# Head scores from two fp16 parts, even and odd heads in the two halves of the partitions, row scores read in pairs

**Trace summary.** The page is one execution under the profiler, slowest core; times in us unless marked ns, Lnnn a source line. Parts: engine busy times, 40 slices in busy tenths (PEclk is TensorE's granted clock), DMA queues, the critical chain, the costliest instruction groups (busy, mean ns, idle before and its releaser), DMA issues.

```text
span 1498.2 us, 23297 instructions
## 1 busy us (share of the span) xinstructions
PE 1390.4 (93%) x8981; PEld 812.7 (54%) x9010; DVE 1030.7 (69%) x1826; ACT 593.2 (40%) x925; POOL 276.4 (18%) x495
## 2 busy tenths in 40 slices
PE   4899899899999999999699999999999999999998
PEld 1344333333333333333476767777767777777776
DVE  9987678778787878788476884753547535475363
ACT  4567355556555556567254311122111221112210
POOL 5014061625343343611000000000000000000000
PEclk9999889999999999999799999999999999999999
DMA  5012213333335244233464411100011000010000
GB/s 179 6 33 78 69 63 104 116 107 106 112 100 144 97 115 124 100 89 128 149 206 131 136 59 43 44 29 1 1 41 47 29 1 2 32 54 29 1 1 28
DMA packets 68584, 109.88 MB, mean 73 GB/s; under 512 B 13424, under 2 KB 38136, under 8 KB 68456
## 3 DMA queue, kind: packets, MB, share of 16 engines
q1 hardware_dynamic: 67447, 107.96, 23.2%
q0 software_dynamic: 1024, 0.40, 0.1%
HBM read 86.59 MB, written 21.35 MB: 72 GB/s over the span
## 4 chain that ended last, share of the span: by engine, by line
PE 37%; DVE 8%; DMA 2%; issue 1%; ACT 1%; POOL 1%; POOLq 0%; DVEq 0%; SPq 0%; ACTq 0%
PE double L1658 13%; PE double L1672 10%; PE double L1684 5%; PE double L1737 3%; PE double L1705 2%; PE double L1694 2%; PE double L1724 1%; DVE stats L1845 1%; PE double L1642 1%; DVE f1w L1950 1%; DMA x_early<-scr_x 1%; DVE hid L1892 1%; DVE gate L1890 1%; DVE x_early L1861 1%; DMA out_x<-x_early 1%
## 5 line engine op out<-in xcount | busy, mean ns | idle before, releaser
L1246 DVE TENSOR_REDUCE nmx<-level 128x1 f32<-128x512 f32 x512 | 320.2, 684 | 68.0 <-PE level L875 67.7
L967 ACT ACTIVATE prob<-level 128x512 f32<-128x512 f32 x512 | 267.7, 593 | 130.3 <-PE level L884 129.7
L875 PE MATMUL level<-Ks,Qs 105*128 105x512 bf16 x512 | 201.2, 395 | 18.0 <-DVE nmx L1246 16.7
L1770 ACT ACTIVATE th<-double 128x512 f32<-128x512 f32 x96 | 53.9, 562 | 386.7 <-PE double L1658 214.4
L884 PE MATMUL level<-Qs,Ks 108*128 108x512 bf16 x512 | 195.0, 386 | 0.7 <-ACT prob L967 0.7
L1658 PE MATMUL double<-x_parts,f0w 128*128 128x256 f16 x1408 | 157.8, 275 | 1.7 <-PEq L513 1.6
L1658 PE MATMUL double<-x_parts,f1w 128*128 128x256 f16 x1408 | 155.0, 273 | 0.0
L366 PE MATMUL level<-prob,x_parts 128*128 128x448 bf16 (+1 forms) x527 | 120.4, 383 | 32.5 <-ACT prob L318 15.0
L1658 PEld LDWEIGHTS double<-x_parts,f0w 128*128 128x128 bf16 x1408 | 139.0, 99 | 20.9 <-issue 2.4
L1658 PEld LDWEIGHTS double<-x_parts,f1w 128*128 128x128 bf16 x1408 | 137.6, 98 | 17.9 <-issue 0.3
L1831 POOL TENSOR_TENSOR rstd<-meanvar,halfpow 128x2 f32<-128x2 f32 x22 | 15.2, 691 | 688.2 <-DVE meanvar L1851 688.2
(11 more groups left out here) (207 smaller groups left out, 1897.8 us busy)
## 6 DMA issues: line engine op xcount, KB each, us to landing
scr_q<-splits SPq DMA_DIRECT2D x16, 384.0 KB, 10.0
scr_k<-splits SPq DMA_DIRECT2D x16, 384.0 KB, 3.5
Qs<-scr_q SPq DMA_DIRECT2D x32, 192.0 KB
Ks<-scr_k SPq DMA_DIRECT2D x32, 192.0 KB
hid<-in_f1w1t SPq DMA_DIRECT2D x8, 704.0 KB, 6.0
hid<-in_f1w2t SPq DMA_DIRECT2D x8, 704.0 KB, 4.1
inputs<-in_x SPq DMA_DIRECT2D x8, 512.0 KB, 14.6
inputs<-in_ctx SPq DMA_DIRECT2D x8, 512.0 KB, 16.4
```

Of the source, the lines that this page charges most:

```text
L875: nc.tensor.matmul(pA[n % 3], Qs[0:MAX_ROW, g, j, P * tt:P * (tt + 1)], Ks[0:MAX_ROW, g, j, :], start=True, stop=True).then_inc(s["a_pe"], 1)
L967: nc.scalar.activation(prob[:, c, j, :], pB[(64 * b + 16 * g + 4 * c + j) % 3], ACT.Exp).then_inc(s["exp_done"], 1)
L1246: nc.vector.tensor_reduce(nmx[:, g % 2, u // 4, u % 4:u % 4 + 1], pA[(64 * b + 16 * g + u) % 3], AX.X, ALU.max, negate=True).then_inc(s["m ...
L1770: y = nc.scalar.activation(th[:, 0:m, :], src[:, 0:m, 0:S], ACT.Tanh, scale=0.5 / XS)
```

**Starting point.**

- time, median of 3 runs: 1504.19 us (1499.56 to 1505.08)
- profiled execution: its own time, its span: 1500.98 us, 1498.2 us
- PE busy: 1390.4 us (93%)
- DVE busy: 1030.7 us (69%)
- ACT busy: 593.2 us (40%)
- POOL busy: 276.4 us (18%)

**Task.**

```python
q = jnp.einsum('oc,bct->bot', Wq, layernorm(x)) + bq[None, :, None]
k = jnp.einsum('oc,bcs->bos', Wk, ctx) + bk[None, :, None]
v = jnp.einsum('oc,bcs->bos', Wv, ctx) + bv[None, :, None]
q = q.reshape(8, 16, 16, 512)                       # k, v alike: heads of 16 channels
dot = jnp.einsum('bhdt,bhds->bhts', q, k) / math.sqrt(16)
mask = target_mask[:, :, :, None] * source_mask[:, :, None, :]
dot = mask * dot - (1.0 - mask) * 1.0e6
amap = softmax(dot, axis=-1) * mask
out = jnp.einsum('bhts,bhds->bhdt', amap, v)        # + x, then FFN, attention 2, FFN 2
```

**Patch.**

- q and k are scaled by a power of two and split into two fp16 parts instead of three bf16 parts; a stack then has 48 rows (three products of parts), 9 for the mask and 2 for the maximum. Even heads stand in partitions 0 to 58, odd heads in 64 to 122.
- The four matmuls of a half step come in the order column (lower half), row (upper), row (lower), column (upper), and values come at the end of the second half step.
- Two row scores go into two neighbouring banks and one instruction of DVE reads both; there are two such pairs of banks. Column scores have two banks instead of three.
- The scales need a bound on q and k: the weights and biases are searched for their largest magnitude, and ACT sums the magnitudes of the whole context (8 x 512 KB, loaded a second time) while the levels of the quantisation are made; a chain of small DVE instructions makes the scales from that. The context's peak per sequence is no longer taken on DVE.
- The context has two buffers, and the first q, k and v come one unit later.

```diff
-Q_PART = [0, 0, 0, 1, 1, 2]
-K_PART = [0, 1, 2, 0, 1, 0]
-MASK_ROW = len(Q_PART) * HD
...
+HALF = 64
+MASK_ROW = 3 * HD
...
 MAX_ROW = MASK_ROW + MASK_ROWS
-STACK = MAX_ROW + 3
...
+MASK_BY = 2.0 ** 5
+MAX_BY = 2.0 ** 15
...
         scales_round(0)
+        yield "first scales"
         peaks_round(1)
         scales_round(1)
...
-        xin, cx = inputs[:, 0], inputs[:, 1]
+        xin = inputs[:, 0]
+        cx_other = sb("cx_other", [P, SK, D], F32)
+        cx = [inputs[:, 1], cx_other[:]]
...
-        qr = splits[:, 2 * D:3 * D]
-        qp = [splits[:, 3 * D + 3 * D // 2 * i:3 * D + 3 * D // 2 * (i + 1)].bitcast(BF16).rearrange("p (r t) -> p r t", r=3)
-              for i in range(2)]
-        Qs = sb("Qs", [STACK, NG, G, D], BF16)
-        Ks = sb("Ks", [STACK, NG, G, D], BF16)
+        qp = [splits[:, D * (2 + i):D * (3 + i)].bitcast(FP16).rearrange("p (r t) -> p r t", r=2) for i in range(2)]
+        qb = [splits[:, D * (2 + i):D * (3 + i)].bitcast(BF16).rearrange("p (r t) -> p r t", r=2) for i in range(2)]
+        stacks = sb("stacks", [P, 2, NG * D], F32)
+        Qs, Ks = (stacks[:, i].bitcast(FP16).rearrange("p (g s t) -> p g s t", g=NG, s=2) for i in range(2))
+        Qb, Kb = (stacks[:, i].bitcast(BF16).rearrange("p (g s t) -> p g s t", g=NG, s=2) for i in range(2))
...
-        nmx = sb("nmx", [P, 2, G, DK], F32)
-        nmr = sb("nmr", [P, G, DK], F32)
-        nmp = sb("nmp", [P, 3, G, DK], BF16)
-        nrow = [sb(f"nrow{i}", [3 * G, D], BF16) for i in range(2)]
+        nmx = sb("nmx", [P, 2, 2, 2, DK], F32)
+        nmp = sb("nmp", [P, 2, 2, 2, DK], FP16)
+        nrow = [sb(f"nrow{i}", [2 * G, D], FP16) for i in range(2)]
...
-        level = [W["level"][i][:, c, :] for i in range(2) for c in range(3)]
-        pA, pB = level[0:3], level[3:6]
+        pA = [W["level"][i][:, 0:2, :] for i in range(2)]
+        pB = [W["level"][i][:, 2, :] for i in range(2)]
...
-        FIRST = {3: ("mask", 0, 0), 5: ("q", 0, 0), 6: ("k", 0, 0), 7: ("q", 1, 0), 8: ("k", 1, 0), 9: ("v", 0, 0),
-                 10: ("v", 1, 0)}
+        FIRST = {3: ("mask", 0, 0), 4: ("htop", 0, 0), 5: ("hspread", 0, 0), 6: ("q", 0, 0), 7: ("k", 0, 0), 8: ("q", 1, 0),
+                 9: ("k", 1, 0), 10: ("v", 0, 0), 11: ("v", 1, 0)}
...
+        def row_unit(u):
...
+            j = u % 4 ^ 1
+            return j % 2, j // 2, u // 4
...
             def load_ctx(b):
-                wait(sp, s["v_pe"], 2 * b)
-                wait(sp, s["cx_topped"], b)
-                sp.dma_start(cx[:], c_t[b]).then_inc(s["cx_in"], 16)
+                wait(sp, s["v_pe"], 2 * (b - 1))
+                sp.dma_start(cx[b % 2], c_t[b]).then_inc(cx_in[b % 2], 16)
...
                 for n, to in enumerate((dram["q"], dram["k"])):
                     sp.wait_ge(s["q_pool"], 4 * b + 2 * ot + n + 1)
-                    sp.dma_start(to[b, :, P * ot:P * (ot + 1), :].rearrange("r p t -> p r t"),
-                                 qp[n][:]).then_inc(q_out[n], 16)
+                    to = to[b, :, P * ot:P * (ot + 1), :].rearrange("r p t -> p r t")
+                    high = to[:, 0:3:2, :] if n else to[:, 0:2, :]
+                    sp.dma_start(high, qb[n][:, 0:1, :].broadcast_to([P, 2, D])).then_inc(q_out[n], 16)
+                    sp.dma_start(to[:, 2 - n, :], qb[n][:, 1, :]).then_inc(q_out[n], 16)
...
-                r = 0
-                for m in (3, 2, 1):
-                    rows = slice(HD * r, HD * (r + m))
-                    of = slice(4 * HD * g, 4 * HD * (g + 1))
-                    part = dram["q"][b, Q_PART[r], of, :].rearrange("(d h) t -> d (h t)", d=HD)
-                    parts = dram["k"][b, 0:m, of, :].rearrange("r (d h) t -> r d (h t)", d=HD)
-                    sp.dma_start(Qs[rows, g, :, :].rearrange("p h t -> p (h t)"),
-                                 part.unsqueeze(0).broadcast_to([m, HD, G * D])).then_inc(filled[g], 16)
-                    sp.dma_start(Ks[rows, g, :, :].rearrange("p h t -> p (h t)"), parts).then_inc(filled[g], 16)
-                    r += m
-                rq, rk = dram["rowq"][b], dram["rowk"][b]
-                sp.dma_start(Qs[MASK_ROW:MAX_ROW, g, :, :],
-                             rq.unsqueeze(1).broadcast_to([MASK_ROWS, G, D])).then_inc(filled[g], 16)
-                sp.dma_start(Ks[MASK_ROW:STACK, g, :, :],
-                             rk.unsqueeze(1).broadcast_to([MASK_ROWS + 3, G, D])).then_inc(filled[g], 16)
+                of = slice(4 * HD * g, 4 * HD * (g + 1))
+                for h in range(2):
+                    at = HALF * h
+                    for to, src in ((Qb, dram["q"]), (Kb, dram["k"])):
+                        parts = src[b, :, of, :].rearrange("r (d s h) t -> h r d s t", s=2, h=2)[h]
+                        sp.dma_start(to[at:at + MASK_ROW, g, :, :], parts).then_inc(filled[g], 16)
+                    rq, rk = dram["rowq"][b], dram["rowk"][b, 0:STACK - MASK_ROW]
+                    sp.dma_start(Qb[at + MASK_ROW:at + MAX_ROW, g, :, :],
+                                 rq.unsqueeze(1).broadcast_to([MASK_ROWS, 2, D])).then_inc(filled[g], 16)
+                    sp.dma_start(Kb[at + MASK_ROW:at + STACK, g, :, :],
+                                 rk.unsqueeze(1).broadcast_to([STACK - MASK_ROW, 2, D])).then_inc(filled[g], 16)
...
+            for lo, hi, home in ((0, 4, flat_stacks), (4, 7, splits[:]), (7, 8, homes[7])):
+                sp.dma_start(home.rearrange("p (b k d) -> p b k d", k=SK, d=D),
+                             A["ctx"][lo:hi].rearrange("b (k p) d -> p b k d", p=P)).then_inc(s["ctx_in"], 16)
+            next(weights)
+            load_x(1)
             sp.wait_ge(s["mask_done"], 1)
-            sp.dma_start(dram["rowq"], rowq).then_inc(s["mask_out"], 16)
-            sp.dma_start(dram["rowk"], rowk).then_inc(s["mask_out"], 16)
-            load_x(1)
-            sp.wait_ge(s["mask_out"], 32)
+            store_masks()
...
                 if not ending:
+                    load_ctx(b + 2)
                     load_x(b + 2)
...
+                elif kind == "htop":
+                    pe.wait_ge(s["htopped"], 5)
+                    nc.tensor.matmul(pM[0:5, 0:P], htops[:, 0:5], keep["identf"][:], start=True,
+                                     stop=True).then_inc(s["htop_pe"], 1)
+                elif kind == "hspread":
+                    pe.wait_ge(s["htop_diag"], 1)
+                    nc.tensor.matmul(pM[:, 0:5], W["ones"][0:5, :], htop5[:, 1:6], start=True,
+                                     stop=True).then_inc(s["hspread"], 1)
...
-                        x = nc.tensor.matmul(pM[0:3 * G, P * tt:P * (tt + 1)], nmp[:, :, :, tt], keep["identb"][:],
+                        x = nc.tensor.matmul(pM[0:2 * G, P * tt:P * (tt + 1)], nmp[:, :, :, :, tt], keep["identb"][:],
...
                     pe.wait_ge(filled[g], FILL * (b + 1))
                 n = 64 * b + 16 * g + u
-                wait(pe, s["max_done"], n - 2)
-                j, tt = u // 4, u % 4
-                nc.tensor.matmul(pA[n % 3], Qs[0:MAX_ROW, g, j, P * tt:P * (tt + 1)], Ks[0:MAX_ROW, g, j, :],
+                if u % 2 == 0:
+                    wait(pe, s["max_done"], n // 2 - 1)
+                h, half, tt = row_unit(u)
+                rows = slice(HALF * h, HALF * h + MAX_ROW)
+                nc.tensor.matmul(pA[n // 2 % 2][:, h, :], Qs[rows, g, half, P * tt:P * (tt + 1)], Ks[rows, g, half, :],
                                  start=True, stop=True).then_inc(s["a_pe"], 1)
...
             def column_scores(b, g, c, j):
                 if c == 0 and j == 0:
-                    pe.wait_ge(maxrow[g], 16 * (b + 1))
+                    pe.wait_ge(maxrow[g], 32 * (b + 1))
                 n = 64 * b + 16 * g + 4 * c + j
-                wait(pe, s["exp_done"], n - 2)
-                nc.tensor.matmul(pB[n % 3], Ks[:, g, j, P * c:P * (c + 1)], Qs[:, g, j, :],
+                wait(pe, s["exp_done"], n - 1)
+                rows = slice(HALF * (j % 2), HALF * (j % 2) + STACK)
+                nc.tensor.matmul(pB[n % 2], Ks[rows, g, j // 2, P * c:P * (c + 1)], Qs[rows, g, j // 2, :],
                                  start=True, stop=True).then_inc(s["b_pe"], 1)
...
                         nb, ng, u0, next_one = row_units(b, g, c)
                         jobs = MISC.get((g, c), [None, None])
                         for half in range(2):
-                            for j in (2 * half, 2 * half + 1):
-                                column_scores(b, g, c, j)
-                                if not (last and next_one):
-                                    row_scores(nb, ng, u0 + j)
-                            if half == 0:
+                            column_scores(b, g, c, 2 * half)
+                            if not (last and next_one):
+                                row_scores(nb, ng, u0 + 2 * half)
+                                row_scores(nb, ng, u0 + 2 * half + 1)
+                            column_scores(b, g, c, 2 * half + 1)
```

(167 more changed lines are left out.)

48 lines of the change are left out of this document (19 added, 29 removed).

**Predicted.** The prediction took PE's order to set the attention's pace before the change and DVE after it. It summed 1504 - 92 (attention) + 13 (start) = 1425 us and predicted 1422 us, range 1380 to 1468.

**After the run.** The edit saved 2.5% of the run time.

The changed kernel takes 1464.23 us (median of four runs, 1460.22 to 1465.61) against 1501.88 us, a ratio of 0.9748 (95% interval 0.9711 to 0.9784). It is faster, by 38 us; 82 us were forecast.

A forecast was written before the change was run, and what follows sets the result against it.

The forecast's parts named there:

- PE needs half the slots for scores, up to 14 us less per sequence: Head attention on PE: neighbouring score matmuls run side by side, 128 needing 64 slots of 0.22 us; up to 14 us less.
- DVE falls to 48 us per sequence and then sets the pace, at about 84% load, so a sequence takes 57 to 58 us: Head attention: DVE work falls from 56 to 48 us per sequence of about 70 us; over 7.6 sequences -92 us.
- The two column banks: Head attention: waits between DVE, ACT and PE stay; stalling ACT at values was part of a 1520 us case, slower 0.05.
- ACT works 40 us per sequence: Head attention before the change: of a sequence of about 70 us, ACT works 40 us.
- A pair read saves 1,368 - 1,211 ns, 5.0 us per sequence: Row maxima on DVE: one reduce over 1,024 elements replaces two of 512; 32 pair reads save 5.0 us per sequence.
- The start loses 13 us: Start: DVE gets peak reduces and the scale chain, about 5 us; ACT waits for 4 MB of context, 8 us more.
- Pair reads and the new banks together: Head attention: pair reads save DVE 5.0 us per sequence, while waits between DVE, ACT and PE stay with two column banks.

**Why the prediction was right in its direction and wrong in its size.**

**Main cause.** A sequence of the head attention went from 68 to 62 us, and the largest part of that is that score matmuls from the two halves of the partitions run side by side: with everything else as changed but all four matmuls of a half step (two column and two row scores) in the same half, the kernel takes 1495.1 us instead of 1464.2, against 1501.9 us before. That is 31 us.
A second part, which the prediction doesn't name, is the second buffer of the context. Before, PE waited for the context's load in six sequences (14.1 us in all, and the granted clock fell behind three of the waits), and the step in which it then makes k took 9.9 us on average, now 5.9; with the overlap taken away it still takes only 6.8. So some 3 us in each of six sequences, about 19 us by this estimate, come from the buffer. This is read from the traces; no run has the second buffer alone.
Against that, the exponential got dearer: with its new scale operand taken out the kernel takes 1452.6 us, 12 us less.
The overlap isn't worth more because PE's slots stopped being what is waited for: PE runs ahead by two column scores and two pairs of row scores at most, and then waits for ACT or DVE.

- *PE needs half the slots for scores, up to 14 us less per sequence.* Right as a mechanism: a column and a row score start within 0.01 us of each other. But taking the overlap away costs 31 us over eight sequences, about 4 us each, and a step (four column scores, four row scores, one round of values; 16 to a sequence) in which PE has nothing else to do now takes 3.06 us, where the fastest such step of before took 2.85. What the overlap saves shows in steps in which PE also makes q, k, v or transposes. The Trainium skill, "TensorE: Matmul & The Clock Gate", Part 3 (Packing small matmuls), says that matmuls in distinct row groups run concurrently and start about 4 ns apart; this trace agrees as far as its hundredths go.
- *DVE falls to 48 us per sequence and then sets the pace, at about 84% load, so a sequence takes 57 to 58 us.* This is the step that failed. The load was nearly right (80% of 62 us is 50 us), but it isn't what sets the pace of most steps. With the row maxima of half as many scores, DVE's work on them fell from 62 to 38 us in 100, and the kernel gained 20 us, about 15 of them in four of the 16 steps of a sequence and 4.5 ahead of the attention's first column score; a step without other jobs gained nothing (3.06 us). That step is a loop over two exponentials, the last column score, the values and the next first column score: 0.42 + 1.26 + 0.06 + 0.32 + 1.00 us, and seven of 16 steps take just this long. Shorter exponentials brought it to 2.88 us, shorter values to 2.64 us. The two column banks were named in the prediction, but no price was put on them: with two scores in stock ACT runs dry while PE, whose program has the values there, multiplies them.
- *ACT works 40 us per sequence.* That took the exponential at 592 ns. The diff gives it a per-partition scale operand, and it takes 681 ns: 75% of 62 us is 47 us. This term was put at nothing.
- *A pair read saves 1,368 - 1,211 ns, 5.0 us per sequence.* These were durations of single records, which overlap when reads stand back to back. At the start of the attention, where DVE alone holds things up, 16 single reads take 9.66 us before and 8 pair reads 9.14 us after: 0.065 us per pair, 2.1 us per sequence. The first line is of before, the second of after:

```profile
175.65 9.66 DVE L1246 TENSOR_REDUCE nmx<-level 128x1 f32<-128x512 f32 x16 [1.68 <-PE level L875]
```

```profile
177.34 9.14 DVE L1333 TENSOR_REDUCE nmx<-level 128x2 f32<-128x1024 f32 x8 [4.54 <-PE level L925]
```

- *The start loses 13 us.* It loses nearly nothing: the first row maximum starts at 177.34 us instead of 175.65, but the first column score at 193.31 instead of 193.39. ACT did wait 10.1 us once for the context, and its sums add work (63.6 us busy in the first 100 us instead of 53.1), yet neither held up the attention.
- *Pair reads and the new banks together.* With three single banks each the kernel takes 1473.5 us, so this part is worth 9 us, less what the granted clock took, which was lower there (0.95 against 1.00 over 420 to 520 us); it moves waits from DVE to ACT more than it removes them.

The misses partly cancel: the context's 19 us and the 13 us that the start didn't lose stand against a gain from the overlap and DVE that was put much too high and an exponential that got dearer. That the measured time lies no further from the forecast owes something to luck.

What stays open: the second context buffer wasn't run alone, and the parts above need not add up. How the 20 us that DVE still costs, the 12 us of the exponentials and the values' share add up when taken away together wasn't tried, nor was another division of the small jobs between the half steps.

**What to carry to other kernels.**

Count the results that an engine may put ahead of each reader (the banks), and lay one step out in time with every wait before trusting a load of 80 or 90%: the longest loop through a buffer, not the busiest engine, gave the commonest step to the hundredth here. Price the lesser lines of a diff too: a second buffer for the context, listed last among the changes, was worth about 19 us by the traces, and a scale operand cost 12. When a fast engine is made faster, ask first what it does between two feedings of its readers, here 1.4 us for the values with only two exponentials in stock. For engines that read back to back take the spacing of records, not their length, and look in the diff for operands that change the price of an instruction that stays.

**What the runs showed of the hardware that was not expected.**

- A scale given as a per-partition operand makes the exponential of 128 x 512 slower by 89 to 90 ns (681 against 592 ns before and 591 ns with a constant). The Trainium skill, "ScalarE: Activation LUTs", What ACT_TABLE_LOAD costs, gives about 93 ns for each such operand; the trace nearly agrees.
- With the two row scores of a pair swapped, the matmul next to the column score in the program reads the same half of the partitions, and still a row score starts 0.01 us behind the column score, while matmuls that all lie in one half start 0.22 us apart. The weight loads tell them apart, since the first row score of a pair carries the wait for DVE: its load comes behind the other one's in 222 of 242 pairs, and in none of the changed kernel. So PE loads the row score of the free half ahead of one that stands before it in the program, and by the start times multiplies it first too.
- With shorter values PE waited more for DVE, and the granted clock fell from 2.4 to 1.2 GHz for a stretch of most sequences: less work on TensorE made some of its work slower, eight passes of 256 columns taking 1.08 us at 348.21 us where they take 0.64 us at 344.43:

```profile
344.43 0.64 PE L946 MATMUL pV<-prob,vt 128*32 128x256 f32 x8
...
348.21 1.08 PE L946 MATMUL pV<-prob,vt 128*32 128x256 f32 x8
```
